# The two Tanh activations after the last copy for U, and another order of VectorE's, ScalarE's and TensorE's work inside one attention batch

### What is the reference?

```python
# x: (32, 256, 288), cond: (32, 288); D=64, 16 heads of 18, hidden 1152
U, _ = jnp.linalg.qr(P)                        # P: (288, 64)
R = expm(skew(silu(cond) @ W.T + b))           # one 64x64 rotation per batch
z = jnp.einsum('btn,nd->btd', x, U)
x = x + jnp.einsum('btd,nd->btn', jnp.einsum('btd,bde->bte', z, R) - z, U)
mod = silu(cond) @ ada_w.T + ada_b
shift_msa, scale_msa, gate_msa, shift_mlp, scale_mlp, gate_mlp = split(mod, 6)
gate_msa, gate_mlp = tanh(gate_msa), tanh(gate_mlp)
h = rmsnorm(x, g1) * (1 + scale_msa) + shift_msa
q, k, v = split_heads(h @ qkv_w.T + qkv_b)     # q, k: rmsnorm per head, q scaled
o = softmax(q @ k.T) @ v
x = x + gate_msa * (o @ proj_w.T + proj_b)
h2 = rmsnorm(x, g2) * (1 + scale_mlp) + shift_mlp
x = x + gate_mlp * (gelu(h2 @ fc1_w.T + fc1_b) @ fc2_w.T + fc2_b)
```

### Which lines change?

In setup, ScalarE applies the two Tanh after its last copy for U, ahead of the first copies of G, and no longer ahead of the five copies of the inverse. GpSimd's second increment of `ready` follows the shift table of the second phase; the gate tables behind it signal a new semaphore `gates`, on which the first `x2_tile` and the MLP's first `squares` wait. In the attention step, pieces of the lists of ScalarE, VectorE and TensorE stand in another order; each list holds the same pieces, and ScalarE's third exponential of a batch stands at the end of a step where it stood at the start of the next.

```diff
--- before.py
+++ after.py
@@ -310,13 +310,17 @@
                 v = mod[:, scl:scl + KT, :].rearrange("r c b -> r b c")
                 link(nc.gpsimd.tensor_scalar(moda[:, :, ph, 0:KT], v, 1.0, BIG_NORM * RS, ALU.add, ALU.mult))
                 link(nc.gpsimd.tensor_scalar(moda[:, :, ph, 0:KT], moda[:, :, ph, 0:KT], gs[:, ph:ph + 1], None, ALU.mult))
-                link(nc.gpsimd.tensor_copy(moda[:, :, ph, KT:AB], mod[:, sh:sh + KT, :].rearrange("r c b -> r b c")))
+                shift = nc.gpsimd.tensor_copy(moda[:, :, ph, KT:AB], mod[:, sh:sh + KT, :].rearrange("r c b -> r b c"))
+                if ph:
+                    shift.then_inc(ready, 1)
+                else:
+                    link(shift)
             pool.wait_ge(gate_t, 1)
             for ph, gt in enumerate((6, 15)):
                 link(nc.gpsimd.tensor_scalar(modg[:, :, ph], mod[:, gt:gt + KT, :].rearrange("r c b -> r b c"),
                                              1.0 / WS, None, ALU.mult))
             nc.gpsimd.tensor_tensor(modb[:], mod[:, 15:18, :].rearrange("r c b -> r b c"),
-                                    b2[:, None, :].broadcast_to([R, B, KT]), ALU.mult).then_inc(ready, 1)
+                                    b2[:, None, :].broadcast_to([R, B, KT]), ALU.mult).then_inc(keep["gates"], 1)
 
         def on_scalar(act):
             nc.scalar.preload_act_table_set("natural_log_exp_and_others")
@@ -375,9 +379,6 @@
             for n in range(D - 1 - EXPM, UNITS):
                 diagonal(n)
 
-            act.wait_ge(mod_sb, 2)
-            nc.scalar.activation(mod[:, 6:9], mod[:, 6:9], ACT.Tanh)
-            nc.scalar.activation(mod[:, 15:18], mod[:, 15:18], ACT.Tanh).then_inc(gate_t, 1)
             for k in range(5):
                 act.wait_ge(inv_pe, k + 2)
                 nc.scalar.activation(XT[(k + 1) % 2][:], GA[0][0:D, 0:D], ACT.Copy).then_inc(inv_act, 1)
@@ -386,6 +387,9 @@
             act.wait_ge(inv_pe, 10)
             nc.scalar.activation(UT[:, 2 * R:].rearrange("p (a r) -> p a r", r=REST),
                                  GA[0][:, None, 0:REST].broadcast_to([128, R // REST, REST]), ACT.Copy).then_inc(inv_act, 1)
+            act.wait_ge(mod_sb, 2)
+            nc.scalar.activation(mod[:, 6:9], mod[:, 6:9], ACT.Tanh)
+            nc.scalar.activation(mod[:, 15:18], mod[:, 15:18], ACT.Tanh).then_inc(gate_t, 1)
 
             def basis(q):
 
@@ -1063,19 +1067,18 @@
             def body(batch, centre):
                 if fixed(centre, B):
                     head(0)
-                exponential(batch(-1), 2)
+                head_log(batch(0), 0)
+                exponential(batch(-1), 3)
                 squares(batch(1), 1)
                 if fixed(centre, -1):
                     basis(8)
                     basis(10)
-                exponential(batch(-1), 3)
-                head_log(batch(0), 0)
                 heads_out(batch(-1), 0)
                 head_exp(batch(0), 0)
                 normalised_high(batch(-2))
                 exponential(batch(-1), 4)
+                root_log(batch(1))
                 head_squares(batch(0), 1)
-                root_log(batch(1))
                 heads_out(batch(-1), 1)
                 root_exp(batch(1))
                 exponential(batch(-1), 5)
@@ -1085,23 +1088,24 @@
                 if fixed(centre, -2):
                     basis(4)
                     basis(6)
+                exponential(batch(-1), 6)
                 head_log(batch(0), 1)
-                exponential(batch(-1), 6)
                 head_exp(batch(0), 1)
                 exponential(batch(-1), 7)
                 high(batch(1), 0)
                 heads_out(batch(-1), 2)
-                high_halves(batch(0), 0)
                 high(batch(1), 1)
-                heads_out(batch(-1), 3)
                 high(batch(1), 2)
                 if fixed(centre, -1):
                     basis(12)
                     basis(14)
+                high_halves(batch(0), 0)
+                heads_out(batch(-1), 3)
                 high_halves(batch(0), 1)
                 exponential(batch(0), 0)
                 head_squares(batch(1), 0)
                 exponential(batch(0), 1)
+                exponential(batch(0), 2)
                 squares(batch(2), 0)
                 if fixed(centre, B):
                     head(2)
@@ -1289,6 +1293,8 @@
                     dve.wait_ge(keep_in[q], uses(m, 16, 16))
                     dve.wait_ge(x2_out[q], uses(m, 16, 16))
                 dve.wait_ge(pj_mm, at(m, 3, k + 1))
+                if fixed(m, 0) and k == 0:
+                    dve.wait_ge(keep["gates"], 1)
                 nc.vector.scalar_tensor_tensor(x2s[q][:, k], rb[f"pj{k}"][:, 0:T], vector(keep["gate"], m, 2 * GT, k), x1k[q][:, k],
                                                ALU.mult, ALU.add).then_inc(x2_sb, 1)
 
@@ -1303,46 +1309,46 @@
                     basis(11)
                 copy_turned(batch(0), 3)
                 head_sums(batch(1), 0)
+                head_guard(batch(1), 0)
                 qk_out(batch(1), 1)
-                head_guard(batch(1), 0)
                 normalised(batch(-1))
                 if fixed(centre, B - 1):
                     head(0)
+                kv_out(batch(1), 1)
                 head_first(batch(1), 0)
+                mean_square(batch(2))
                 head_second(batch(1), 0)
-                kv_out(batch(1), 1)
-                mean_square(batch(2))
                 normalised_low(batch(-1))
                 if fixed(centre, B - 1):
                     head(1)
                 head_sums(batch(1), 1)
                 root_first(batch(2))
-                head_guard(batch(1), 1)
                 head_third(batch(1), 0)
                 root_second(batch(2))
                 head_gain(batch(1), 0)
+                head_guard(batch(1), 1)
+                head_norm(batch(1), 0)
                 root_third(batch(2))
-                head_norm(batch(1), 0)
                 scaled(batch(2), 0)
+                scaled(batch(2), 1)
                 head_first(batch(1), 1)
-                scaled(batch(2), 1)
                 x2_tile(batch(-1), 0)
                 head_second(batch(1), 1)
                 scaled(batch(2), 2)
+                low(batch(2), 0)
                 head_third(batch(1), 1)
                 head_gain(batch(1), 1)
-                low(batch(2), 0)
-                head_norm(batch(1), 1)
                 low(batch(2), 1)
                 low(batch(2), 2)
+                head_norm(batch(1), 1)
                 x2_tile(batch(-1), 1)
+                low_second(batch(1))
                 x2_tile(batch(-1), 2)
-                low_second(batch(1))
+                qk_out(batch(2), 0)
                 reciprocals(batch(0))
                 if fixed(centre, -2):
                     basis(13)
                     basis(15)
-                qk_out(batch(2), 0)
                 copy_turned(batch(1), 0)
 
             basis(1)
@@ -1485,17 +1491,17 @@
                 qkv(batch(1), 0, 1, centre)
                 scores(batch(0), 0)
                 turn(batch(0), 2, centre)
+                scores(batch(0), 1)
                 from_basis(batch(2), centre)
                 if fixed(centre, -2):
                     for q in range(8, 12):
                         basis(q)
-                scores(batch(0), 1)
                 scores(batch(0), 2)
                 turn(batch(0), 3, centre)
                 qkv(batch(1), 1, 0, centre)
                 scores(batch(0), 3)
+                scores(batch(0), 4)
                 values(batch(0), 0)
-                scores(batch(0), 4)
                 qkv(batch(1), 1, 1, centre)
                 square_sum(batch(2), centre)
                 values(batch(0), 1)
@@ -1503,11 +1509,11 @@
                     pe.wait_ge(tr_sb, at((None, B - 1), 4, 2))
                     head()
                 scores(batch(0), 5)
-                scores(batch(0), 6)
                 to_basis(batch(3), centre)
                 if fixed(centre, -3):
                     for q in range(4, 8):
                         basis(q)
+                scores(batch(0), 6)
                 project(batch(-1), 0, centre)
                 scores(batch(0), 7)
                 values(batch(0), 2)
@@ -1654,6 +1660,8 @@
 
             def squares(fr):
 
+                if fixed(fr, 0):
+                    act.wait_ge(keep["gates"], 1)
                 act.wait_ge(x_in[fr[1] % 2], uses(fr, 80, 80))
                 x = xp[fr[1] % 2].rearrange("r k b t -> r k (b t)")
                 nc.scalar.activation(sq[:, 0:2], x[:, 0:2], ACT.Square)
@@ -1932,7 +1940,7 @@
         keep |= {"scores": [ctx.enter_context(nc.psum_tensor(f"scores{j}", [128, 2, 512], F32)) for j in range(2)],
                  "heads_out": ctx.enter_context(nc.psum_tensor("heads_out", [128, 512], F32)),
                  "ring": [ctx.enter_context(nc.psum_tensor(f"ring{j}", [128, 512], F32)) for j in range(3)]}
```

(2 more changed lines are left out.)

### What did one profiled run look like?

How to read it: one execution, slowest core, us unless ns; L and a number is a source line. 1 busy time by engine, 2 the same in 40 slices (tenths; PEclk the granted TensorE clock), 3 DMA queues, 4 the chain that set the end, 5 groups by cost and what they waited for, 6 DMA issues and landing times.

```text
span 1319.8 us, 33609 instructions
## 1 busy us (share of the span) xinstructions
PE 1246.2 (94%) x11851; PEld 711.9 (54%) x11851; DVE 1029.2 (78%) x2358; ACT 886.6 (67%) x1760; POOL 302.1 (23%) x342
## 2 busy tenths in 40 slices
PE   8998869999999999999999999799999999999997
PEld 5887535555555555555555555454444444444443
DVE  5786578889898999999899998676666766676763
ACT  4785266878777787878778787756556565556562
POOL 3577011111211111221111111102121122121121
PEclk9998988999999999999999999999999999999999
DMA  7621112232313223231322222121211111211111
GB/s 174 177 78 43 30 49 82 86 105 74 117 63 113 83 92 99 76 117 60 117 83 92 95 64 89 61 68 45 89 45 45 44 44 47 84 44 44 44 45 37
DMA packets 71033, 100.44 MB, mean 76 GB/s; under 512 B 20152, under 2 KB 48984, under 8 KB 70872
## 3 DMA queue, kind: packets, MB, share of 16 engines
q1 hardware_dynamic: 70968, 99.57, 24.3%
HBM read 57.06 MB, written 23.07 MB: 61 GB/s over the span
## 4 chain that ended last, share of the span: by engine, by line
PE 81%; DVE 8%; issue 3%; DMA 3%; ACT 2%; SPq 1%; POOL 1%; DVEq 0%; ACTq 0%; POOLq 0%
PE scores L1835 17%; PE ring L1426 9%; PE ring L1479 8%; PE heads_out L1467 8%; PE scores L1848 7%; PE heads_out L1848 7%; PE ring L1439 4%; PE scores L1455 4%; PE scores L612 4%; PE ring L1861 2%; PE ring L1408 2%; PE ring L1396 1%; DVE x2s L1292 1%; PE scores L649 1%; PE ring L1872 1%
## 5 line engine op out<-in xcount | busy, mean ns | idle before, releaser
L973 ACT ACTIVATE pt<-scores 128x1024 f32<-128x1024 f32 x256 | 263.8, 1033 | 144.1 <-PE scores L1455 142.6
L1652 ACT ACTIVATE g<-scores,b1s 128x512 f32<-128x512 f32 x144 | 98.6, 686 | 124.7 <-PE scores L1835 124.1
L1426 PE MATMUL ring<-wh,hha 128*128 128x432 f16 x384 | 134.8, 352 | 30.2 <-DVE hha L1176 28.9
L1765 DVE CAST gh<-g 128x512 f16<-128x512 f32 x144 | 70.6, 490 | 114.3 <-ACT g L1652 113.8
L1835 PE MATMUL scores<-hh,wh 128*128 128x512 f16 x432 | 151.7, 382 | 2.7 <-DVE hh L1755 2.1
L1467 PE MATMUL heads_out<-pt,va 128*32 128x256 f32 x2048 | 137.0, 385 | 2.4 <-ACT OT L982 2.4
L1767 DVE TENSOR_TENSOR pt<-g,gh 128x512 f16<-128x512 f32 x144 | 115.8, 804 | 5.0
L1835 PE MATMUL scores<-hl,wh 128*128 128x512 f16 x288 | 109.7, 381 | 0.0
L1835 PE MATMUL scores<-hh,wl 128*128 128x512 f16 x288 | 109.7, 381 | 0.0
L1479 PE MATMUL ring<-oh,wh 128*128 128x256 f16 x384 | 105.6, 275 | 1.8 <-DVE ol L1282 1.6
L1479 PE MATMUL ring<-ol,wh 128*128 128x256 f16 x384 | 104.7, 273 | 0.0
(11 more groups left out here) (268 smaller groups left out, 3113.2 us busy)
## 6 DMA issues: line engine op xcount, KB each, us to landing
recs<-recs_d SPq DMA_DIRECT2D x128, 128.0 KB, 2.7
xs<-x_in SPq DMA_DIRECT2D x32, 384.0 KB, 3.4
x1k<-x SPq DMA_DIRECT2D x32, 384.0 KB, 2.9
x_d<-x2s SPq DMA_DIRECT2D x32, 384.0 KB, 2.4
y_out<-ys SPq DMA_DIRECT2D x32, 256.0 KB, 2.9
Gb<-G SPq DMA_DIRECT2D x64, 96.0 KB, 3.1
xp<-x_d SPq DMA_DIRECT2D x8, 768.0 KB, 4.8
pt<-x_d SPq DMA_DIRECT2D x8, 768.0 KB, 4.7
```

The costliest lines, as they stand in the source:

```text
L973: nc.scalar.activation(pt[hp % 4][:].rearrange("p e k t -> p (e k t)"), SP[hp % 2][:].rearrange("p e n -> p (e n)"), ACT.Exp).then_inc(p_s ...
L1426: mm = nc.tensor.matmul(o[:, 0:432], x[p][:, k, 128 * t:128 * t + 128], w[:, k, c], start=(n == 0), stop=(n == 6))
L1652: nc.scalar.activation(g[j % 3][:], H1[j % 3][:], ACT.Gelu_apprx_tanh, bias=b1[:, j:j + 1], scale=1.0 / WS).then_inc(g_sb, 1)
L1765: nc.vector.tensor_copy(gh[:, j], g[j % 3][:]).then_inc(gh_sb, 1)
```

### How long did it take before?

| | value |
|---|---|
| median of 3 runs | 1326.14 us (1325.85 to 1331.45) |
| profiled execution | 1321.55 us, span 1319.8 us |
| TensorE matmul busy | 1246.2 us, 94% |
| VectorE busy | 1029.2 us, 78% |
| ScalarE busy | 886.6 us, 67% |
| GpSimd busy | 302.1 us, 23% |
| 500 to 600 us (attention): TensorE, VectorE, ScalarE busy | 96.16, 91.14, 78.28 us |
| 900 to 1300 us (MLP): TensorE, VectorE, ScalarE busy | 399.42, 271.73, 235.51 us |

### What was expected?

Attention was taken as bound by nearly full TensorE (96.16 of 100 us) and VectorE (91.14), with waits at each step's end. Sum: 1326.1 - 1.4 (setup) - 7.5 (attention) = about 1317 us, 8 in 10 between 1302 and 1332.

### Faster or slower?

New time over old: 1.0165, so slower.

The changed kernel takes 1350.24 us, median of 4 runs (1343.68 to 1357.32); the kernel before took 1328.8 us beside it (1325.85 to 1331.85). The ratio is 1.0165, 95% interval 1.0121 to 1.0209: slower, where faster was forecast, and outside the range. The profiled execution after has a span of 1354.5 us, so it is one of the slower of its runs; the medians lie 21.4 us apart, the spans of the two profiled executions 34.7 us.

A forecast was written before the change was run, and what follows sets the result against it.

The forecast's parts named there:

- the last low half end over a microsecond sooner: Attention step: the last low half, ending at 604.41 before, should end over a microsecond sooner under the new order.
- stays the same: Attention step's end: ScalarE's work before the copy ending at 604.62, which frees VectorE's second low half, was taken as unchanged.
- The wait of the first q/k/v product for the last low half: Attention, TensorE at each step's end: this wait, 15.3 us over 25 steps, should go.
- the step closes over the turn: Attention: one 0.44 us output tile moves behind VectorE's second low half, so most of the 0.9 us returns as a wait.
- 0.2 to 0.3 us a step: Attention: the gain expected to remain per step, 6 to 10 us in all.
- The ceiling argument: Attention: TensorE's two waits at the step's end total 0.9 us a step, 28 us over 32 steps, the new order's ceiling.
- The way to the other side: Attention: later squares stop TensorE mid-step; costing 0.4 us a step more than gained gives 1337 us; slower by over 0.5%: 0.14.
- The setup term: Setup: moving table load and both Tanh off the inverse's copy, held 1.75 us, gains about 1.4 us.
- the 0.3 us of the forecast: Setup: the Tanh behind the last copy for U may delay the first G copy by some 0.3 us.
- The MLP: The MLP part of the kernel was forecast not to change.

### Why was the prediction wrong?

Faster was forecast, 1317 us in a range of 1302 to 1332 us, and the kernel takes 1350.24 us: a ratio of 1.0165 (1.0121 to 1.0209).

**The main cause** is that VectorE normalises the last heads (`head_norm(batch(1), 1)`) behind the low halves of the next batch (`low`). ScalarE's head halves (`high_halves`) wait for it, VectorE's second low half of q and k (`low_second`) waits for those, and TensorE's first turn of q and k (`turn`) for VectorE. With this one line put back in the changed kernel, the time fell to a ratio of 1.006 (1.0032 to 1.0088), the attention step from 22.03 to 21.46 us (21.08 before the change), and TensorE's wait at the turn from 28.2 to 1.9 us in 560 us. The rest, about 0.4 us a step, comes from ScalarE's squares, now taken behind one more exponential each, so that TensorE waits for the square sum: with VectorE's whole list put back the ratio was 1.0061 and the step 21.51 us, and with the squares put back as well they were 0.9961 (0.9934 to 0.9987) and 21.09 us. The squares were not tried on top of the one line.

**The step that failed** is that the prediction let the last low half end over a microsecond sooner at no cost to the turn's own path, with the sentence that ScalarE's work ahead of the last head halves "stays the same", so that they end where they ended, at 604.62 in the trace of before, and VectorE goes on at once. The amount of ScalarE's work did stay the same; its input did not. These halves read what the last head normalisation writes, and the prediction itself had that normalisation move behind the low halves, as the reason why the low halves come sooner. Its effect on the reader was never followed. In the changed kernel the normalisation starts at 643.18, right after the last low half; ScalarE stands idle 0.39 us for it and VectorE 1.03 us for ScalarE. In the run that put ScalarE's whole old list back the same hand-over cost ScalarE 1.69 us a step, the step rose to 23.75 us and the time to 1400.32 us; 0.75 us of that step goes with a granted clock of 0.97 instead of 1.00.

**What was right.** The wait of the first q/k/v product for the last low half, 15.3 us over 25 steps, did go. That the step closes over the turn was said too, with the saving coming back there; but the sum let 0.2 to 0.3 us a step stay as gain, where the step lost 0.95 us. The ceiling argument (0.9 us of waits a step) bounds a gain and says nothing about new waits, and those were the larger: TensorE's waits at the turn, for the last low half and for the square sum came to 40.2 us in 560, against 21.9 before.

**The way to the other side** was named as the square sum making TensorE stop mid-step, with 1337 us. The wait is real, 12.0 us over 24 steps. But with the squares alone put back it vanished and the time did not move: 1354.28 us, ratio 1.0177 (1.0126 to 1.0227), step 21.97 us. The saved time reappeared as waits of the scores for exponentials (10.7 us against 3.5) and at the turn (30.8 against 28.2). With VectorE's old list in place, the same edit took 0.42 us off the step. So this was the second cause, priced as if it were the only one.

**The setup term** of about 1.4 us: the setup part alone gave a ratio of 0.9992 (0.9972 to 1.0012), which neither shows nor excludes it. In that run's chain the Tanh, behind the last copy for U, delay the first copy of G by 0.28 us, the 0.3 us of the forecast. The granted clock moves the same part of setup by up to 5 us from one execution to the next (from the first copy of the inverse to the first copy of G 13.85 to 18.9 us in eight traces of the new setup), so the rest of the term stays open. That run's step was 21.20 us, 0.12 us longer than before though its lists of attention are the same ones. TensorE's wait at the turn is longer by as much, 9.2 us against 6.6 in 560 us; no run shows why, and over 30 steps it would outweigh the term.

**The MLP** does not change: 448.6 us against 448.7 from the last high half of attention's output on, as forecast.

### What carries over to other kernels?

When an instruction is moved up in an in-order list, follow what it passes: each piece that it overtakes gets later, and the reader of that piece, on another engine, may carry more of the step than the one that was helped. Here 0.96 us of low halves (0.49 and 0.47) passed one 0.76 us normalisation, with ScalarE, VectorE and TensorE waiting for it in turn. Of two waits in one step, the removal of one may bring nothing until the other is gone: the square sum's wait was worth 0.06 us a step in the changed kernel and 0.42 us with VectorE's old list. So price them together and test them one on top of the other.

### What did the runs show of the hardware?

VectorE's instruction for the last low half, 32x256, which reads the two tiles h and hha in SBUF, has no fixed duration. From the view of one line (min/median/max of 32, in ns), before, after, and with only the normalisation back:

```profile
L1176 DVE SCALAR_TENSOR_TENSOR hha<-h,ab,hha x32: 473/840/842, 160.1 to 814.6; 32x256 f16<-32x256 f32 x32
```

```profile
L1180 DVE SCALAR_TENSOR_TENSOR hha<-h,ab,hha x32: 473/474/476, 162.0 to 841.6; 32x256 f16<-32x256 f32 x32
```

```profile
L1180 DVE SCALAR_TENSOR_TENSOR hha<-h,ab,hha x32: 474/1030/1037, 156.6 to 824.7; 32x256 f16<-32x256 f32 x32
```

The long ones are those that meet GpSimd at work: before, each of the 31 long ones starts while a GpSimd instruction runs, after, none of the 32 overlaps one, and with only the normalisation back each of the 29 long ones overlaps one. (Two short ones of that run overlap one as well.) One of them, in the run with only the normalisation back, where the low half runs from 652.22 to 653.24:

```profile
652.25 0.71 POOL L959 TENSOR_TENSOR stk<-qk,stk 128x288 f16<-128x288 f32 x1 [9.17 <-ACT stk L1058]
652.93 0.90 POOL L960 TENSOR_TENSOR stk<-qk,stk 128x288 f16<-128x288 f32 x1
```

GpSimd's own addition (L952) pays as well, with 722 ns at best and 1276 in the median in the changed kernel; each of its long ones starts while VectorE's multiplication of attention's output by the reciprocals (L1280, 1.2 us) runs. The Trainium skill, SBUF — State Buffer, "SBUF: two separate sides", says that VectorE's instructions with two SBUF inputs and GpSimd's that read SBUF share one port pair as an exclusive lock. These durations agree with it.

VectorE's 21 us less busy time after the change comes from here: the durations of all low halves (`hla` and `hha`) add up to 69.6 us before and 46.0 us after. Part of what was called work before was this waiting. To be rid of it did not help, because the normalisation that the low halves overtook then held the step.
